# Layer 1's attention output in a two-layer cross-attention kernel: split with tokens in the partitions and transposed by DMA

**Profile.** The page is one execution under the profiler, slowest core; times in us unless marked ns, Lnnn a source line. Parts: engine busy times, 40 slices in busy tenths (PEclk is TensorE's granted clock), DMA queues, the critical chain, the costliest instruction groups (busy, mean ns, idle before and its releaser), DMA issues.

```text
span 1528.0 us, 50721 instructions
## 1 busy us (share of the span) xinstructions
PE 1487.3 (97%) x20548; PEld 1060.5 (69%) x20548; DVE 1078.0 (71%) x2787; ACT 1116.9 (73%) x2501; POOL 920.4 (60%) x1036
## 2 busy tenths in 40 slices
PE   4799999999999999999999999999999999999997
PEld 2477667777667777667777667777667777667765
DVE  7676777676777676777676777676777676777653
ACT  4577777777777777777777777777777777777773
POOL 4366656656656665656656656666656656656643
PEclk9899999999999999999999999999999999999999
DMA  6533343333343333343333343332343333343211
GB/s 150 139 69 67 61 80 75 66 72 66 61 80 74 67 72 68 60 80 74 67 72 66 62 80 73 68 72 64 64 80 73 68 72 67 60 81 72 56 33 33
DMA packets 167208, 109.34 MB, mean 72 GB/s; under 512 B 82058, under 2 KB 166146, under 8 KB 166978
## 3 DMA queue, kind: packets, MB, share of 16 engines
q1 hardware_dynamic: 166978, 106.12, 34.0%
HBM read 21.32 MB, written 3.67 MB: 16 GB/s over the span
## 4 chain that ended last, share of the span: by engine, by line
PE 95%; DVE 2%; ACT 1%; issue 1%; DMA 0%; POOL 0%; POOLq 0%; ACTq 0%
PE proj L545 16%; PE proj L531 16%; PE ops L643 12%; PE proj L678 6%; PE sps L617 6%; PE sps L612 6%; PE ops L636 5%; PE proj L557 5%; PE sps L618 5%; PE mps L479 3%; PE mps L573 3%; PE proj L496 2%; PE mps L586 2%; PE sps L586 1%; PE ops L496 1%; PE proj L664 1%
## 5 line engine op out<-in xcount | busy, mean ns | idle before, releaser
L1386 POOL TENSOR_TENSOR KA<-k,KA 64x375 f16<-64x375 f32 x512 | 470.4, 919 | 318.4 <-ACT k L889 290.9
L946 ACT ACTIVATE prob<-sps 128x448 f32<-128x448 f32 (+1 forms) x768 | 396.7, 548 | 71.2 <-PE sps L612 38.4
L888 ACT ACTIVATE KA<-proj 64x375 f16<-64x375 f32 x512 | 244.8, 478 | 150.3 <-PE proj L531 147.2
L1162 DVE TENSOR_REDUCE mx<-mps 112x1 f32<-112x375 f32 x512 | 255.9, 541 | 118.8 <-PE mps L586 65.7
L1162 DVE TENSOR_REDUCE mx<-sps 112x1 f32<-112x375 f32 x448 | 222.7, 539 | 19.8 <-PE sps L586 19.8
L643 PE MATMUL ops<-V,prob 128*64 128x65 f32 (+3 forms) x6144 | 199.8, 221 | 0.0
L643 PEld LDWEIGHTS ops<-V,prob 128*64 128x64 f32 (+3 forms) x6144 | 186.5, 130 | 14.0 <-issue 6.3
L617 PE MATMUL sps<-qA,KA 128*128 128x112 f16 x1536 | 192.8, 214 | 3.5 <-DMA qB<-mT 2.4
L618 PE MATMUL sps<-qB,KB 128*128 128x112 f16 x1536 | 191.8, 214 | 0.0
L617 PEld LDWEIGHTS sps<-qA,KA 128*128 128x128 f16 x1536 | 146.8, 98 | 38.8 <-issue 14.0
L531 PE MATMUL proj<-ctxh,wh 128*128 128x375 f16 x512 | 167.3, 327 | 0.5 <-ACT k L889 0.5
(11 more groups left out here) (139 smaller groups left out, 3209.8 us busy)
## 6 DMA issues: line engine op xcount, KB each, us to landing
KB<-KA SPq DMA_DIRECT2D x64, 384.0 KB, 5.6
qA<-qh SPq DMA_DIRECT2D x128, 112.0 KB, 2.5
K<-kh SPq DMA_DIRECT2D x64, 192.0 KB, 5.1
ctx<-in_ctxT SPq DMA_DIRECT2D x32, 375.0 KB, 5.8
q<-qh SPq DMA_DIRECT2D x64, 112.0 KB, 3.0
KR<-kh SPq DMA_DIRECT2D x128, 48.0 KB, 2.0
K<-kl SPq DMA_DIRECT2D x32, 192.0 KB, 5.0
x<-in_x SPq DMA_DIRECT2D x32, 112.0 KB, 2.2
```

Of the source, the lines that this page charges most:

```text
L888: nc.scalar.activation(KA[r, 2 * t + half, 0:S], bank[r, 0:S], ACT.Copy)
L946: nc.scalar.activation(prob[0:rows, u % NPROB, :], sps[0:rows, u % 2, 0:G], ACT.Exp, scale=SCALE1 if layer else SCALE0).then_inc(exp_done[ ...
L1162: nc.vector.tensor_reduce(mx[layer][0:T, at:at + 1], bank, AX.X, ALU.max).then_inc(max_done[layer], 1)
L1386: nc.gpsimd.tensor_tensor(out, a, hi, ALU.subtract).then_inc(done, 1)
```

**Timings so far.**

| what | value |
|---|---|
| median of 3 runs | 1528.75 us (1526.59 to 1530.63) |
| profiled execution, its own time | 1529.84 us |
| its span | 1528.0 us, 50721 instructions |
| granted TensorE clock | 0.993 of full speed |
| TensorE busy (matmul) | 1487.3 us, 97% |
| TensorE weight loads | 1060.5 us, 69% |
| VectorE | 1078.0 us, 71% |
| ScalarE | 1116.9 us, 73% |
| GpSimd | 920.4 us, 60% |
| DMA queue of the kernel | 106.12 MB, 34.0% of 16 engines' span |
| chain that ended last | TensorE 95%, VectorE 2%, ScalarE 1%, issue 1% |

**Computes.**

```python
# layer 0: LayerNorm, ternary weights, residual
xn = layer_norm(x, ln_gamma, ln_beta)
q, k, v = xn @ bit_quant(Wq).T + bq, context @ bit_quant(Wk).T + bk, context @ bit_quant(Wv).T + bv
out = softmax(q @ k.T * SCALE) @ v               # per head
x = x + (out @ bit_quant(Wo).T + bo)
# layer 1: RMSNorm, full weights, residual
normed = x * rsqrt(mean(x ** 2) + EPS) * norm_w
q, k, v = normed @ wq, context @ wk, context @ wv
ctx = softmax(q @ k.T) @ v                       # per head; ctx is [112, 16 * 64]
x = x + ctx @ wo                                 # wo is [1024, 256]
...
```

**Patch.** Layer 1's normalised output is split into high and low parts where it is, with tokens in the partitions, in halves of 512 channels. Two DMA transposes a batch, one per half, each of both parts, bring it to the layout with channels in the partitions. TensorE's transposes of it and ScalarE's evictions of them are gone, and so is the turn of a proj bank that they took. The second normalised x (layer 1's, xT1) is evicted and split ahead of a key tile instead of behind it, and the last value tile of layer 0 moves ahead of layer 1's queries.

```diff
-            if name in ("oT1", "V0.2"):
+            if name == "V0.2":
@@ SyncE
+            def turn_output1(half, b):
+                sp.wait_ge(ol1_ready, b * 2 + half + 1)
+                sp.dma_start_transpose(oT1s[:, half].rearrange("p a k t -> p (a k) t"),
+                                       on1s[0:T, half].rearrange("t a k d -> t (a k d)")).then_inc(oT1_in[half], 16)
...
                     gather_keys0(m)
+                if b is not None:
+                    turn_output1(0, b)
                 if m is not None and m < LAST:
                     load(m + 1)
+                if b is not None:
+                    turn_output1(1, b)
@@ TensorE
-            def transpose_out(half, b):
-                bank, full = take(f"oT{half}", b)
-                pe.wait_ge(o_done[1], b * 4 + 2 * half + 2)
-                for i in range(4):
-                    at = P * (4 * half + i)
-                    mm = pe.transpose(bank[:, T * i:T * i + T], on1[0:T, at:at + P], ident[0:T, 0:T])
-                mm.then_inc(full, 1)
...
-                pe.wait_ge(ol1_ready, b * 2 + half + 1)
+                pe.wait_ge(oT1_in[half], b * 16 + 16)
+                oh, ol = oT1s[:, half, 0], oT1s[:, half, 1]
...
                     k1(2)
+                    if m is not None:
+                        value_tile0(2, m, 1 - parity)
                     queries1(0, n)
                     rows0(1, m)
-                    if m is not None:
-                        value_tile0(2, m, 1 - parity)
-                    if b is not None:
-                        transpose_out(1, b)
                     queries1(1, n)
@@ ScalarE
+                if n is not None:
+                    transposed_x(1, n)
                 if b is not None and n is not None:
                     key_tile(1, 1, 1.0, 0.0, n)
-                if n is not None:
-                    transposed_x(1, n)
...
-                    output1(0, b)
...
-                        output1(1, b)
@@ VectorE
             def output1_hi(half, b):
-                taken(dve, f"oT{half}", b)
-                at = slice(4 * half, 4 * half + 4)
-                nc.vector.tensor_copy(oh1[:, at, :], o32_1[:, at, :]).then_inc(oh1_ready, 1)
+                dve.wait_ge(o_done[1], b * 4 + 2 * half + 2)
+                nc.vector.tensor_copy(on1s[0:T, half, 0].rearrange("t k d -> t (k d)"),
+                                      on1[0:T, 8 * D1 * half:8 * D1 * half + 8 * D1]).then_inc(oh1_ready, 1)
...
-                    normalise1(2, b)
+                    output1_hi(0, b)
                 if n is not None:
                     x_hi(1, n)
                 if b is not None:
+                    normalise1(2, b)
                     normalise1(3, b)
                 maxima(0, range(4), m)
...
-                    output1_hi(0, b)
+                    output1_hi(1, b)
@@ GpSimd: output1_lo(0) ahead of x_lo(1), then key_tile1(1), output1_lo(1), key_tile1(2)
```

More of the change, by code:

```diff
@@ L48 @@
 RMS_EPS = 1e-6
-LAYER1 = ("V1.3", "V1.4", "mT1", "V1.5", "oT0", "O1")
+LAYER1 = ("V1.3", "V1.4", "mT1", "V1.5", "O1")
 AHEAD = ("xT0", "q0", "K0.0", "K0.1", "V0.0", "V0.1")
@@ L55 @@
     ["V1.3", "V1.4", "V1.5"]
-    + ["K1.0", "O0", "V0.0", "K1.1", "oT0"]
+    + ["K1.0", "O0", "V0.0", "K1.1"]
     + ["V0.1", "K1.2", "q1.0", "q1.1", "K1.3", "V1.0", "K1.4", "V1.1", "K1.5", "K1.6", "O1", "K1.7", "V1.2"]
@@ L175, in build @@
         on1 = sb("on1", [P, H * D1], F32)
-        o32_1 = sb("o32_1", [P, 8, T], F32)
-        oh1 = sb("oh1", [P, 8, T], F16)
-        ol1 = sb("ol1", [P, 8, T], F16)
+        on1s = sb("on1s", [P, 2, 2, 4, P], F16)
+        oT1s = sb("oT1s", [P, 2, 2, 4, T], F16)
         key_const_in = sem("key_const_in")
@@ L203, in build @@
         row_read = [sem(f"row_read{i}") for i in range(2)]
-        out_full = [sem(f"out_full{i}") for i in range(2)]
-        out_read = [sem(f"out_read{i}") for i in range(2)]
+        out_full = sem("out_full")
+        out_read = sem("out_read")
         ctx_in = sem("ctx_in")
@@ L249, in build @@
         ol1_ready = sem("ol1_ready")
+        oT1_in = [sem(f"oT1_in{i}") for i in range(2)]
         out_stored = sem("out_stored")
@@ L258, in place @@
         def place(name, b):
-            if name in ("oT1", "V0.2"):
-                i = name == "V0.2"
-                return ops[:, int(i), :], out_full[i], out_read[i], b
+            if name == "V0.2":
+                return ops[:, 1, :], out_full, out_read, b
             if name in ROW_TURNS:
@@ L597, in transpose_max0 @@
                 weighed(b)
-                if b >= 2:
-                    taken(pe, "oT1", b - 2)
                 pe.transpose(ops[0:H, 0, 0:T], mx[0][0:T, :], ident[0:T, 0:T]).then_inc(max0_turned, 1)
@@ L673, in project_out1 @@
                     pe.wait_ge(proj_read[i], before)
-                pe.wait_ge(ol1_ready, b * 2 + half + 1)
+                pe.wait_ge(oT1_in[half], b * 16 + 16)
+                oh, ol = oT1s[:, half, 0], oT1s[:, half, 1]
                 for k in range(4 * half, 4 * half + 4):
                     w = slice(C * k, C * k + C)
-                    for n, (oo, ww) in enumerate(((oh1, wh1), (oh1, wl1), (ol1, wh1))):
-                        mm = pe.matmul(proj[0:T, i, 0:C], oo[:, k, :], ww[:, 3, w],
+                    for n, (oo, ww) in enumerate(((oh, wh1), (oh, wl1), (ol, wh1))):
+                        mm = pe.matmul(proj[0:T, i, 0:C], oo[:, k % 4, :], ww[:, 3, w],
                                        start=k == 0 and n == 0, stop=k == 7 and n == 2)
@@ L784, in body @@
                     transpose_x(1, n)
-                if b is not None:
-                    transpose_out(0, b)
                 w1(8)
                 if n is None:
-                    transpose_out(1, b)
                     project_out1(0, b)
@@ L947, in exp @@
                                      scale=SCALE1 if layer else SCALE0).then_inc(exp_done[layer], 1)
[L949 to L952, removed]
             def output0(i, n):
@@ L1018, in body @@
                         values0(1, m)
+                if n is not None:
+                    transposed_x(1, n)
                 if b is not None and n is not None:
                     key_tile(1, 1, 1.0, 0.0, n)
-                if n is not None:
-                    transposed_x(1, n)
                 if b is None:
                     w1_part(3)
-                else:
-                    output1(0, b)
                 if b is not None and m is not None:
                     values0(1, m)
-                if n is None:
-                    output1(1, b)
-                else:
+                if n is not None:
                     if b is not None:
                         key_tile(1, 2, 1.0, 0.0, n)
-                    queries1(0, n)
                     if m is not None:
                         values0(2, m)
-                    if b is not None:
-                        output1(1, b)
+                    queries1(0, n)
                     queries1(1, n)
@@ L1328, in body @@
                 else:
-                    output1_hi(0, b)
+                    output1_hi(1, b)
                 if n is None:
-                    output1_hi(1, b)
                     second_residual(b, 1 - parity)
@@ L1431, in output1_lo @@
                 pool.wait_ge(oh1_ready, b * 2 + half + 1)
-                at = slice(4 * half, 4 * half + 4)
-                lo_part(ol1[:, at, :], o32_1[:, at, :], oh1[:, at, :], ol1_ready, b * 2 + half + 1)
+                hi, lo = (on1s[0:T, half, i].rearrange("t k d -> t (k d)") for i in range(2))
+                lo_part(lo, on1[0:T, 8 * D1 * half:8 * D1 * half + 8 * D1], hi, ol1_ready, b * 2 + half + 1)
             def body(b, n, m, parity):
@@ L1459, in body @@
                     key_tile0(1, m)
+                if b is not None:
+                    output1_lo(0, b)
                 if n is not None:
+                    x_lo(1, n)
                     if b is not None:
                         key_tile1(1, n)
-                    x_lo(1, n)
                 if b is not None:
-                    output1_lo(0, b)
+                    output1_lo(1, b)
                 if b is not None and n is not None:
                     key_tile1(2, n)
-                if b is not None:
-                    output1_lo(1, b)
                 if n is not None:
```

**Outcome.** The kernel now needs 1.6% less time.

| | before | after |
|---|---|---|
| median | 1528.92 us (4 runs, 1526.59 to 1530.63) | 1504.58 us (4 runs, 1503.33 to 1504.99) |
| profiled execution, its span | 1529.84 us, 1528.0 us | 1503.33 us, 1501.5 us |
| DMA queue of the kernel | 106.12 MB, 34.0% | 120.81 MB, 42.8% |
| one loop body, from one transfer of the row maxima to the next | 45.87 us | 45.06 us |

The ratio of after to before is 0.9839 (95% interval 0.9827 to 0.9851): 24.3 us less.

A forecast was written before the change was run, and what follows sets the result against it. The prediction took TensorE, busy for 97% of the span, to bound the kernel. From 1528.75 us it took 27.5 for the transposes and added 3 for the end and 3 for other waits: 1507 us, range 1498 to 1536.

The forecast's parts named there:

- 0.86 us a batch: TensorE time held by the eight removed identity transposes, claimed saved in each of 32 batches: 27.5 us in all.
- What replaces them arrives in time: Both DMA transposes a batch land before TensorE's projection needs them, in 3 to 5 us, perhaps twice that.
- The rival: Two-byte DMA transposes take 12 us each, second half about 9 us late every batch: about 1780 us; chance of slower 0.18.
- The casts and subtractions keep their sizes: Splitting the normalised output into high and low parts: its casts and subtractions were claimed unchanged in size.
- 3 us come back at the end: Program end: second half's path of about 1 us becomes an unhidden landing of about 4 us, adding 3 us.
- 3 us of the saving go into other waits: Some TensorE saving is lost to other waits, as ScalarE and VectorE follow closely: an estimated 3 us.

**Why the prediction held, and what it did not see.**

Forecast were 1507 us with a range of 1498 to 1536; measured were 1504.58 us against 1528.92 before.

The main cause is TensorE's own time. TensorE bounds the kernel (97% busy before and after), and the change takes eight identity transposes a batch from it. With the same eight transposes put back on TensorE, unread, into the kernel after, the time went to 1530.01 us, 25.4 us more and level with the kernel before. The forecast had 0.86 us a batch; the loop body became 0.81 us shorter (45.87 to 45.06).

- **"What replaces them arrives in time": held.** The forecast gave a transfer 3 to 5 us, perhaps twice that, and a room of 12 and 11 us between issue and use; the median landing is 4.8 us, the longest 7.5. The forecast put the split halves at about 792 and 797.5 and the first issue at about 794 on the clock of the trace before; on that clock they came at 791.98, 797.32 and 793.93. With every DMA transpose issued twice the kernel took 1506.33 us and waited for the DMA in the last batch alone. The rival, transfers of 12 us that end late in every batch, has nothing in the trace. The Trainium skill, Advanced Engine Details and Errata, X-Bar Transpose (TRN2), says that transpose DMAs are as fast as regular ones. From issue to landing the trace agrees: plain copies of 192 and 384 KB landed in 5.1 and 5.6 us, a transpose of 224 KB in 4.8 us (medians).
- **"The casts and subtractions keep their sizes": not quite.** With tokens in the partitions each instruction has 512 elements in place of 448 in each partition. GpSimd's subtraction went from 1.03 to 1.16 us, VectorE's cast from 0.38 to 0.42. In the loop TensorE did not wait for either.
- **"3 us come back at the end": 2.3 us behind the last normalisation.** The last batch cannot hide the transfer, as said. About 1.8 of the 2.3 us are the two transfers: a kernel with the same DMA transposes had 9.45 us from the last normalisation's product to the end at full clock, where the kernel before had 7.63. The other 0.5 us came with a granted clock of 0.50 to 0.53, the 1.2 GHz level, for about 3 us in the last projection. That is not shown to be a cost of the change: with TensorE's transposes kept and only the order changed, one trace shows the same drop, and the same 24 matmuls took 4.39 us in place of 2.87.
- **"3 us of the saving go into other waits": mis-sized.** 0.05 us a batch went (0.86 less 0.81), 1.6 us in all. 31 bodies at 0.81 us make 25.1 us. From the last transfer of the row maxima to the end the trace after is 0.2 us longer than the trace before (25.15 against 24.94), which includes the 2.3 us above and, on the other side, the last body's transposes and 4 us at a granted 0.65 that only the trace before has. Together that makes 24.9 us of less time, against 24.3 between the medians; the difference is less than the spread of the runs.
- **What the sum left out: the new order.** The change also evicts and splits the second normalised x ahead of a key tile, and moves a value tile of layer 0 ahead of layer 1's queries. The forecast gave no term to either. Alone, in the kernel before, the two moves are worth nothing (1528.67 us). But with the DMA transposes and the old order the kernel took 1516.17 us, 11.6 us more than with both: layer 1's queries then waited 17.4 us for the low part of x in place of 6.0 us of issue, because TensorE came to them sooner by the four transposes that were gone. That the forecast came out although it had not looked at this is luck: the change brought the moves along, and for the DMA transposes alone the forecast would have been 9 us too low. Either of the two moves alone is enough (1505.63 and 1505.57 us).

**What to carry to other kernels.**

On the engine that bounds the kernel, what an instruction group holds is read from its start to the start of the next, and if its replacement runs elsewhere with room, nearly all of that comes back (here 0.81 of 0.86 us a batch); relief of an engine beside it (here 34.5 us of ScalarE) may bring nothing. Instructions on the bounding engine also hide what other engines prepare for it: when they go, look at the next operand that it waits for, and give that either an earlier place in its producers' order or other work in front of its use. For a DMA in place of an on-engine step, compare issue to landing with the distance to its use, batch by batch, and look at the last batch apart, where nothing hides it. A slow clock in the tail of one trace is not yet a cost of the change: look for it in the traces of the other kernels first.

**What the runs showed of the hardware.**

- The length of the last idle does not settle by itself whether the clock falls. In front of the last projection an idle of 0.90 us was followed by a granted 1.00 in the kernel before (24 matmuls in 2.87 us), and by 0.73 and then 0.50 in the kernel with only the order changed (4.39 us). After an idle of 3.0 us in the kernel after it was 0.53 and 0.50; after 2.81 us in the kernel with the DMA transposes and the old order it stayed at 1.00. What decides it was not looked into.
- The 64 DMA transposes moved 14.7 MB in 59,392 small packets, 928 each, and took SyncE's queue 1.25 us each to issue (median), where a plain one took about 0.6. The time that packets took, as a mean over the 16 DMA engines, grew by 123 us (42.8% of 1501.5 less 34.0% of 1528.0), 8.4 us for each MB, where the plain transfers of before took 4.9. Doubling the transposes added only 75 us more (47.7% of 1503.8), 5.1 us for each MB. Why the first 14.7 MB weighed more than the second was not looked into.
- A wait of 0.15 to 0.2 us in front of a group's first weight load is no proof of a late operand: where the operand was ready 2.4 us early (779.16, for queries that start at 781.55), the same place showed 0.19 us of issue (6.0 us in 32 times), and taking the wait away shortened neither the kernel nor its loop body (45.87 us).
